# A recurrent stage whose candidate input is accumulated by TensorE, with seven fp32 products widened to 64 columns

### What does this kernel compute?

```python
def step(h, x_t):
    hid = jnp.broadcast_to(h[:, None, :], (Bn, Sn, Hn))
    combined = jnp.concatenate([hid, enc_hiddens], axis=2)
    score = jnp.tanh(jnp.einsum('bsk,kh->bsh', combined, W_att))
    score = jnp.einsum('bsh,h->bs', score, V_att[:, 0])
    attn = jax.nn.softmax(score, axis=-1)
    context = jnp.einsum('bs,bsh->bh', attn, enc_hiddens)
    inp = jnp.concatenate([x_t, context], axis=1)
    gz, gr, gh = jnp.split(inp @ Wi + b, 3, axis=1)
    rz, rr, rh = jnp.split(h @ Uh, 3, axis=1)
    z = jax.nn.sigmoid(gz + rz)
    r = jax.nn.sigmoid(gr + rr)
    hh = jnp.tanh(gh + r * rh)
    h_new = z * h + (1.0 - z) * hh
    return (h_new, h_new)
_, outs = jax.lax.scan(step, last_hidden, jnp.swapaxes(dec_seq, 0, 1))
```

### What does the change do?

The products with the state (`uh`), with the kept part (`wa_half`) and with the identity (`input_part`) write 64 columns, the 8 columns repeated eight times; only the first 8 are read. The candidate's input share enters bank 6 as a product with the identity, ahead of the scores, and the turned candidate context is accumulated on it, so that VectorE's addition into `gh` is gone and `u2` reads PSUM. Two unread products of 448 columns in front of the scores are taken away, and the unread one of 320 columns moves from between the two score halves to in front of both.

```diff
--- before.py
+++ after.py
@@ -1043,7 +1043,7 @@
         attn, attnT, shares = sb("attn", [P, C]), sb("attnT", [P, B + 32]), sb("shares", [P, B])
         crows = sb("crows", [P, 3, D])
         wa_half = sb("wa_half", [P, D])
-        gh, kept, tr, tz, u, u2, cand, omz, zh, part = (sb(n, [P, B]) for n in ("gh", "kept", "tr", "tz", "u", "u2", "cand", "omz", "zh", "part"))
+        kept, tr, tz, u, u2, cand, omz, zh, part = (sb(n, [P, B]) for n in ("kept", "tr", "tz", "u", "u2", "cand", "omz", "zh", "part"))
         still = sb("still", [P, 512], BF16)

         with engines_pass(nc) as (block, sig):
@@ -1149,6 +1149,9 @@
                 def gx(gate, s):
                     return GX[:, gate, :, ds(group * STEPS_A_PASS + s, 1)].rearrange("p b a -> p (b a)")

+                def eight_times(cols):
+                    return cols.unsqueeze(1).to_broadcast([P, B, B])
+
                 @block.tensor
                 def _(pe):
                     def keep_busy(bank, cols, n=1):
@@ -1165,10 +1168,10 @@
                         last.then_inc(sig[ready], 1)

                     def input_part(gate, bank, s):
-                        pe.matmul(psum[:, bank, 0:B], cst["ident"][:], gx(gate, s), start=True, stop=False)
-
-                    def turn_part(i, bank, ready, start=False):
-                        pe.matmul(psum[:, bank, 0:B], crows[:, i, :], shares[:], start=start, stop=True)\
+                        pe.matmul(psum[:, bank, 0:B * B], cst["ident"][:], eight_times(gx(gate, s)), start=True, stop=False)
+
+                    def turn_part(i, bank, ready):
+                        pe.matmul(psum[:, bank, 0:B], crows[:, i, :], shares[:], start=False, stop=True)\
                           .then_inc(sig[ready], 1)

                     keep_busy(3, 512, 18)
@@ -1182,25 +1185,26 @@
                                 .then_inc(sig["query_ready"], 1)
                         else:
                             pe.wait_ge(sig["kept_part_ready"], s)
-                            pe.matmul(psum[:, 0, 0:B], wa_half[:], zh[:], start=True, stop=False)
+                            pe.matmul(psum[:, 0, 0:B * B], wa_half[:], eight_times(zh[:]), start=True, stop=False)
                             keep_busy(3, 256)
                             pe.wait_ge(sig["new_part_ready"], s)
                             pe.matmul(psum[:, 0, 0:B], wa[:, 0, :], part[:], start=False, stop=True)\
                                 .then_inc(sig["query_ready"], 1)
                             keep_busy(3, 256)
                             pe.wait_ge(sig["state_ready"], s)
-                        pe.matmul(psum[:, 7, 0:B], uh[:, 2, :], hs, start=True, stop=True)\
+                        pe.matmul(psum[:, 7, 0:B * B], uh[:, 2, :], eight_times(hs), start=True, stop=True)\
                           .then_inc(sig["state_products_ready"], 1)
-                        pe.matmul(psum[:, 5, 0:B], uh[:, 1, :], hs, start=False, stop=False)
-                        pe.matmul(psum[:, 4, 0:B], uh[:, 0, :], hs, start=False, stop=False)
-                        keep_busy(3, 448, 2)
+                        pe.matmul(psum[:, 5, 0:B * B], uh[:, 1, :], eight_times(hs), start=False, stop=False)
+                        pe.matmul(psum[:, 4, 0:B * B], uh[:, 0, :], eight_times(hs), start=False, stop=False)
+                        if s >= 1:
+                            pe.wait_ge(sig["candidate_input_ready"], s)
+                        input_part(2, 6, s)
+                        keep_busy(3, 320)
                         for i in range(2):
                             pe.wait_ge(sig["tanh_ready"], 2 * s + i + 1)
                             for p in range(PAIRS):
                                 last = pe.matmul(psum[32 * p:32 * p + 32, 1, 0:C], vneg[:, i, :], th[:, i, p, :],
                                                  start=i == 0, stop=i == 1)
-                            if i == 0:
-                                keep_busy(3, 320)
                         last.then_inc(sig["scores_ready"], 1)
                         keep_busy(3, 512, 3)

@@ -1217,7 +1221,7 @@
                         pe.wait_ge(sig["context_r_taken"], s + 1)
                         turn_part(0, 5, "gate_r_ready")
                         pe.wait_ge(sig["context_h_taken"], s + 1)
-                        turn_part(1, 6, "context_h_turned", start=True)
+                        turn_part(1, 6, "gate_h_ready")
                         keep_busy(3, 192)
                         pe.wait_ge(sig["context_z_taken"], s + 1)
                         turn_part(2, 4, "gate_z_ready")
@@ -1286,11 +1290,9 @@
                         dve.wait_ge(sig["tanh_r_ready"], s + 1)
                         dve.wait_ge(sig["state_products_ready"], s + 1)
                         dve.scalar_tensor_tensor(u[:], tr[:], 1.0, psum[:, 7, 0:B], ALU.add, ALU.mult).then_inc(sig["reset_ready"], 1)
-                        dve.wait_ge(sig["context_h_turned"], s + 1)
-                        dve.tensor_tensor(gh[:], psum[:, 6, 0:B], gx(2, s), ALU.add).then_inc(sig["candidate_part_ready"], 1)
+                        dve.wait_ge(sig["gate_h_ready"], s + 1)
                         dve.wait_ge(sig["reset_ready"], s + 1)
-                        dve.wait_ge(sig["candidate_part_ready"], s + 1)
-                        dve.scalar_tensor_tensor(u2[:], u[:], 0.5, gh[:], ALU.mult, ALU.add)\
+                        dve.scalar_tensor_tensor(u2[:], u[:], 0.5, psum[:, 6, 0:B], ALU.mult, ALU.add)\
                             .then_inc(sig["candidate_input_ready"], 1)
                         dve.wait_ge(sig["tanh_z_ready"], s + 1)
                         if s >= 1:
```

### Where does the old version spend its time?

The page is one execution under the profiler, slowest core; times in us unless marked ns, Lnnn a source line. Parts: engine busy times, 40 slices in busy tenths (PEclk is TensorE's granted clock), DMA queues, the critical chain, the costliest instruction groups (busy, mean ns, idle before and its releaser), DMA issues. The chain is left out here.

```text
span 5723.7 us, 114464 instructions
## 1 busy us (share of the span) xinstructions
PE 4830.9 (84%) x46091; PEld 3112.9 (54%) x46383; DVE 2904.1 (51%) x9766; ACT 2083.3 (36%) x4120; POOL 574.5 (10%) x1302
## 2 busy tenths in 40 slices
PE   4489999999999997488988988889869897788784
PEld 3256666666666665355555555555534574565563
DVE  5634444444444444276776676767636423334343
ACT  2223222222222222166666666665634332222121
POOL 3300000000000001211111111111110000000000
PEclk6689988899989997699999999999979998888796
DMA  0010000000000001200000000000010001000000
GB/s 24 3 36 2 2 2 2 2 2 2 2 2 2 2 2 41 61 9 4 9 4 9 4 9 4 4 6 1 1 38 1 1 1 42 1 1 1 1 1 9
DMA packets 32296, 49.52 MB, mean 9 GB/s; under 512 B 8244, under 2 KB 23638, under 8 KB 31136
## 3 DMA queue, kind: packets, MB, share of 16 engines
q1 hardware_dynamic: 28448, 38.27, 2.1%
q10 hardware_dynamic: 2304, 2.11, 0.1%
q0 software_dynamic: 1024, 1.78, 0.1%
HBM read 37.72 MB, written 4.19 MB: 7 GB/s over the span
## 5 line engine op out<-in xcount | busy, mean ns | idle before, releaser
L1157 PE MATMUL psum<-g_still,ident_bf 128*128 128x512 bf16 (+6 forms) x3128 | 951.1, 352 | 76.5 <-issue 74.5
L2286 DVE TENSOR_REDUCE l_m<-psum 128x2 bf16<-128x512 f32 x768 | 504.1, 692 | 156.2 <-PE psum L1891 154.1
L1157 PEld LDWEIGHTS psum<-g_still,ident_bf 128*128 128x128 bf16 x3388 | 411.2, 139 | 145.9 <-issue 87.8
L2162 ACT ACTIVATE l_probs<-psum,l_mcol 128x1024 f32<-128x1024 f32 x384 | 406.3, 1109 | 163.3 <-PE psum L1929 163.3
L1891 PE MATMUL psum<-l_kb,l_qmb 32*128 32x256 bf16 x1536 | 297.0, 274 | 55.1 <-DVE l_m L2286 51.2
L1237 ACT ACTIVATE g_th<-g_pre 128x256 f32<-128x256 f32 x512 | 191.7, 417 | 353.2 <-DVE g_pre L1270 353.2
L1929 PE MATMUL psum<-l_qm,l_keys 32*128 32x256 f32 x3072 | 269.3, 424 | 13.3 <-issue 13.3
L1270 DVE TENSOR_TENSOR g_pre<-g_encp,psum 128x256 f32<-128x256 f32 x512 | 192.8, 418 | 172.3 <-PE psum L1188 123.5
L2173 ACT COPY l_heads_out<-psum 128x256 f32<-128x256 f32 (+1 forms) x292 | 130.0, 445 | 373.5 <-PE psum L1955 190.0
L1955 PE MATMUL psum<-l_probs,l_v 128*32 128x256 f32 x3072 | 224.3, 413 | 46.6 <-DVE l_o L2326 29.1
L2286 DVE TENSOR_REDUCE l_cm<-psum 128x4 bf16<-128x256 f32 x400 | 166.1, 428 | 180.0 <-PE psum L1891 179.8
(11 more groups left out here) (565 smaller groups left out, 10043.9 us busy)
## 6 DMA issues: line engine op xcount, KB each, us to landing
s_w<-in_S_w SPq DMA_DIRECT2D x16, 256.0 KB, 5.3
f_w<-in_F_w SPq DMA_DIRECT2D x2, 2048.0 KB, 10.6
l_wf<-in_L_W SPq DMA_DIRECT2D x6, 576.0 KB, 3.7
l_w<-in_L_W SPq DMA_DIRECT2D x1, 3072.0 KB, 10.8
l_nw<-in_L_nw SPq DMA_DIRECT2D x1, 2304.0 KB, 7.9
l_wc<-in_L_W SPq DMA_DIRECT2D x6, 384.0 KB, 3.0
h_w<-in_H_W ACTq DMA_DIRECT2D x16, 129.0 KB, 3.0
h_w<-in_H_W SPq DMA_DIRECT2D x16, 129.0 KB, 3.0
```

The source lines that it names most:

```text
L1157: pe.matmul(psum[:, bank, 0:cols], cst["ident_bf"][:], still[:, 0:cols], start=True, stop=True)
L2162: act.activation(probs[:, u % 2, chunk, :].rearrange("p (g n) -> p g n", g=GROUP), psum[:, 0:GROUP, S * chunk:S * chunk + S], ACT.Exp, bia ...
L2286: dve.tensor_reduce(place, psum[:, c.bank(("max", u, g)), 0:x.tiles * x.width] .rearrange("p (t k) -> p t k", t=x.tiles), AX.X, ALU.min)\
```

### How fast was the old version?

| what | before |
|---|---|
| time, median of three runs | 5717.27 us |
| the profiled execution | 5725.5 us, its span 5723.7 us |
| PE busy | 4830.9 us (84%) |
| VectorE busy | 2904.1 us (51%) |
| ScalarE busy | 2083.3 us (36%) |
| unread products (L1157), 3128 of them | 951.1 us |
| first and last u2 (L1293) of the stage | 453.5 and 2245.3 us |
| mean granted clock of PE over the profiled execution | 0.882 |

### Did it help?

Change in run time: -3.9%.

The changed kernel takes 5489.07 us (median of four runs, 5484.11 to 5493.0) against 5713.88 us for the kernel before in the same comparison; the ratio is 0.9609, with a 95% interval of 0.959 to 0.9628. That is 225 us, where 80 were forecast, and it lies outside the range that was given.

What follows compares the result with a forecast made beforehand. One chain of 256 dependent steps, no engine's total, was the bound. Scores 64 to 77 us plus candidate 15 to 30, less 10 to 15 for widened products, gave about 80 us: 5637 us, range 5550 to 5695.

Steps and rivals of the forecast that it cites:

- That the clock would stay: Recurrent stage: granted clock, 0.89 on average, kept because real columns replace unread ones; range leaves more room for a rise.
- the chain: Recurrent stage: dependent operations from query through scores, context and gates to state, 7.0 us a step; about 80 us saved.
- That the scores would gain 64 to 77 us: At the scores: without the unread product between the halves, second-half scores start 0.25 to 0.3 us sooner, 64 to 77 us.
- That the missing addition would give 15 to 30 us: At the candidate: next operation follows the reset product directly, about 0.12 us sooner, perhaps half let through: 15 to 30 us.
- the z gate's path: At the candidate: this gate's own path lets through perhaps half of the 0.12 us saved by dropping the addition.
- That 64 columns would cost only 10 to 15 us on the chain: Before the new state's product: widened products hide mostly under the 0.22 us between weight loads, costing 10 to 15 us.
- The named way to slower: Recurrent stage: clock falls to about 0.82, stage grows by 150 us, kernel ends near 5785 us; slower given 0.10.

### Why the prediction fell short

The main cause of the measured 225 us is the granted clock of TensorE: the forecast left it at 0.89, and with the widened products it rose to 0.99. With the seven products back at 8 columns and all else as changed the kernel took 5788.0 us at a granted clock of 0.80 in the stage, against 5489.07 us at 0.99; with six of them widened on the kernel before and nothing else, 5584.33 us at 0.99, against 5703.28 us at 0.89.

The shares can be worked out. A step at full clock is read from one score minimum to the next where the granted clock was 1.00. Take 255 of them from the time between the first and the last reset product of the stage; what is left are the breaks between its 4 passes of 64 steps and the low clock.

| kernel | first to last, us | step at full clock, us | left, us |
|---|---|---|---|
| before | 1792.0 | 6.33 | 178 |
| before, six products widened | 1659.2 | 6.35 | 40 |
| changed | 1555.9 | 5.96 | 36 |
| changed, unread products at the scores as before | 1692.5 | 6.48 | 40 |
| changed, VectorE's addition back | 1570.0 | 6.01 | 37 |
| changed, all seven products at 8 columns | 1857.2 | 5.92 | 348 |

Between the first and the last step lie three breaks between passes. VectorE's waits for the first query of a pass show what two of them cost (us in total, times, the longest), first before and then after:

```profile
DVE g_pre L1270 <- PE psum L1181: 25.4, 2, 12.7
```

```profile
DVE g_pre L1274 <- PE psum L1184: 23.4, 2, 11.8
```

At about 12 us each, three breaks make up the 36 to 40 us that every kernel with 64 columns has left. So the low clock within the passes cost about 140 us before and next to nothing after. The 236 us of the stage are 142 us of clock (178 less 36) and 94 us of shorter steps (255 times 0.37).

Point by point:

- **That the clock would stay.** This is the step that failed. The forecast kept the stage's 0.89, since read columns would replace unread ones, and widened only the range for it. It rose to 0.99, and that brought about 142 us of the stage's 236; the chain, for which 80 us were forecast, brought 94. The dips stood in the trace of the kernel before, and a bound for their worth could have been read there: a step of 6.33 us at full clock against a mean of 7.0 us, 178 us over the stage with its breaks.
- **That the scores would gain 64 to 77 us,** because an unread product stood between the two tanh halves' scores and two in front. Right in mechanism for the one between, and nearly in size: the way from the query's sum to the score minimum fell from 1.96 to 1.64 us, 82 us over 256 steps. The two in front had little to give by themselves: at full clock the first weights of the scores load 1.08 us after the query's sum before and 1.05 us after. Their going makes room for the candidate's input product: with all three unread products put back at the scores of the changed kernel those weights load after 1.30 us, and the kernel took 5612.15 us, at the same clock of 0.99.
- **That the missing addition would give 15 to 30 us.** It gives 0.05 us a step, 13 us. With the addition put back alone the kernel took 5496.06 us against 5489.07 us, which can't be told apart. The forecast expected the loss on the z gate's path, but the new part of the state comes the full 0.13 us sooner; the loss is at PE, which loads the weights of that part's product 0.30 us after the part starts instead of 0.22.
- **That 64 columns would cost only 10 to 15 us on the chain.** Right: at full clock the changed step is 5.96 us with them and 5.92 without, 10 us in all. Neighbouring products start their weight loads 0.22 us apart with 8 columns and with 64.
- **The named way to slower,** fewer unread columns letting the clock fall to about 0.82 and the kernel end near 5785 us. It did not come about in the change as it was made; with 8 columns it did, at 0.80 and 5788.0 us. The two parts of the change depend on each other: the rest of it (the unread products, the candidate's input product and the missing addition) brings some 95 us where the products are wide (5584.33 to 5489.07 us), and loses 85 us where they are not (5703.28 to 5788.0 us). How much of that loss is due to the unread products alone was not run.

The Trainium skill says in TensorE: Matmul & The Clock Gate, section What's actually happening, that the lower clock is the default and that activity releases it to the full one. The traces agree with two levels: whole windows at 0.50 and at 1.00.

The Trainium skill also warns, in Trainium Kernel Development and Optimization, section Performance Expectations, that matmul busy time is a bad metric for how close a kernel is to roofline, because matmuls are pipelined. Here it does not tell the clock either: PE was shown busy for 381 of 400 us at a granted clock of 0.89, for 376 at 0.80 and for 379 at 0.99.

What stays open is which of the seven widened products hold the clock. None was widened alone.

### What carries over to other kernels?

In a chain of small dependent products, first compare a step at full clock with the mean step; the difference, less the breaks of the loop, is what the low clock costs. Here these were 142 us, more than anything on the chain. Columns added to small products held the clock here at 0.02 to 0.04 us a step, where separate unread products stood in the way of those that are read. When unread products are taken away, look at the granted clock of the stage afterwards: with the products at 8 columns the rest of this change made the kernel 85 us slower.

### What did the runs show of the hardware that was not expected?

The granted clock fell to its lower level every 20 us or so although PE was shown busy for 95% of the stage (381.49 of 400 us). 56 more columns in each of the small fp32 products ended that, at 0.02 to 0.04 us a step (6.35 against 6.33, 5.96 against 5.92).
